# A recommendation tower on one core: first layer packed and run two tiles late, Gram in four column groups, five fields by one-hot

### What does this kernel compute?

```python
# B, N, D = 2048, 32, 256; all float32; tables of 1000, 1250 or 12500 rows
e = jnp.stack([tbl_0[ids[:, 0]], ..., tbl_31[ids[:, 31]]], axis=1)   # B, 32, 256
dots = jnp.einsum('bnd,bmd->bnm', e, e)
z = dots[:, iu, ju]                             # the 496 pairs i < j
h = jnp.concatenate([z, dense_ctx], axis=1)     # B, 512
h = jnp.maximum(h @ W_top1 + b_top1, 0.0)       # 512 x 512
h = jnp.maximum(h @ W_top2 + b_top2, 0.0)       # 512 x 256
y = h @ W_top3                                  # 256 x 1
```

### What was edited?

Five fields go by one-hot instead of four, so a tile takes 27 gathers, and the ring has 20 buffers. Each sample's Gram matrix is a 32x32 matmul of its own, four side by side in the column groups; a step's groups are issued in two portions at successive pairs, and dots are copied per 64 samples. Layer 1 has half the rows: the copies keep columns 16 to 31, the triangle of the first 16 fields goes to `low`, and 15 small DMAs a tile place it in the unused rows of `dots`; the three layers of tile t run in tile t+2. Bias 1 goes with the activation, one 128-column block at a time. The last tile takes no packing: its layer 1 is unpacked with weights of its own, first over 96 samples, then over 32.

```diff
-K = 4
+K = 5
...
-RING = 24
+RING = 20
...
+LAG = 3
+SHARES = [range(0, 4), range(4, 8)]
+UNITS = [(0, 1), (2, 3)]
+LAST_UNITS = [(0, 1), (2,), (3,)]
...
-FIRST_PICK_AT = [3, 6, 9, 12]
-SPLIT_AT = [0, 3, 6, 9]
-PICK_AT = [1, 3, 9, 11]
-LAYER1_AT = [4, 5, 6, 7]
-LAYER2_AT = 10
-LAYER3_AT = 12
+FIRST_PICK_AT = [2, 4, 6, 9, 11]
+SPLIT_AT = [0, 2, 4, 6, 9]
+PICK_AT = [4, 6, 8, 10, 12]
+LAYER1_AT = {0: [0], 1: [1], 2: [2, 3]}
+LAYER2_AT = 5
+LAYER3_AT = 7
+EARLY_LAYER1_AT = {9: [0], 10: [1], 11: [2, 3]}
...
+        def units_before(q):
+            t = (PAIR * q + PAIR - 1) // NGT
+            fresh = q < first_pair(t) + 2
+            return unit_number(t - 1, 0) if fresh and t >= 2 else 0
...
+        def dots_of_quadrant(copy, t, u, q):
+            steps = units_of(t)[u]
+            src = gram_ps[Q * q:Q * q + Q, unit_number(t, u) % 2, 0:GROUPS * len(steps), :].rearrange("p g j -> p j g")
+            here = slice(SS * steps[0] + q, SS * (steps[-1] + 1), 4)
             for jj in range(P // Q):
-                lo = 1 if jj == 0 else 0
-                c0 = Q * (q % SPC) + NJ * jj
-                src = gram_of(s % 2)[Q * q:Q * q + Q, :, c0 + lo:c0 + NJ]
-                dst = dots[Q * jj:Q * jj + Q, t % 2, lo:NJ, SS * s + q:SS * (s + 1):4]
-                last = copy(dst, src.rearrange("p g j -> p j g"))
+                j0 = HALF + NJ * jj
+                last = copy(dots[Q * jj:Q * jj + Q, t % 2, :, here], src[:, j0:j0 + NJ, :])
+            if t < LAST:
+                own = Q * (t % 2)
+                return copy(low[own:own + HALF, :, here], src[0:HALF, 0:HALF, :])
+            for jj in range(P // Q):
+                last = copy(wide[Q * jj:Q * jj + HALF, :, here], src[0:HALF, NJ * jj:NJ * jj + NJ, :])
             return last
...
+                sp.wait_ge(dots_low, unit_number(t + 1, 0))
+                sp.wait_ge(dots_high, unit_number(t + 1, 0))
+                own = Q * (t % 2)
+                for c in range(HALF - 1):
+                    jj, j = divmod(c + 1, NJ)
+                    sp.dma_start(dots[Q * jj + HALF + c + 1:Q * jj + Q, t % 2, j, :],
+                                 low[own + c + 1:own + HALF, c, :]).then_inc(packed[t % 2], 16)
+                sp.dma_start(dots[HALF:Q, t % 2, 0, :], dense_t[:, t * P:(t + 1) * P]).then_inc(packed[t % 2], 16)
...
-                for g in range(GROUPS):
+                for g in groups:
                     for h in range(DH):
-                        for c in range(COLS):
-                            b0 = t % 2 * P + s * SS + 4 * g + SPC * c
-                            x = xt[:, h, b0:b0 + SPC, :].rearrange("p b f -> p (b f)")
-                            w = Q * SPC
-                            last = nc.tensor.matmul(gram_of(s % 2)[w * c:w * c + w, g, :], x, x,
+                        for c in range(4):
+                            x = xt[:, h, t % 2 * P + s * SS + 4 * g + c, :]
+                            last = nc.tensor.matmul(gram_ps[Q * c:Q * c + Q, n % 2, GROUPS * (s - steps[0]) + g, :], x, x,
                                                     start=(h == 0), stop=(h == DH - 1))
-                last.then_inc(multiplied, 1)
+                if s == steps[-1] and groups[-1] == GROUPS - 1:
+                    last.then_inc(multiplied, 1)
...
+            def last_layer1(samples):
+                for b in range(KH):
+                    for j in range(2 * NJ):
+                        x = wide[:, j - NJ, samples] if j >= NJ else dots[:, LAST % 2, j, samples]
+                        last = nc.tensor.matmul(mlp_ps[:, b, samples], w1_last_sb[:, j, b * P:(b + 1) * P], x,
+                                                start=(j == 0), stop=(j == 2 * NJ - 1))
+                last.then_inc(layer1_done, KH)
...
+                    if t >= 2:
+                        for b in LAYER1_AT.get(i, []):
+                            layer1(t - 2, b)
...
-                nc.scalar.activation(h1[:, :], mlp_ps[:, :], ACT.Relu).then_inc(h1_ready, 1)
+                for b in range(KH):
+                    last = nc.scalar.activation(h1[:, b, :], mlp_ps[:, b, :], ACT.Relu, bias=b1_sb[:, b:b + 1])
+                last.then_inc(h1_ready, 1)
```

More of the change, by code:

```diff
@@ L15 @@
 NF = 32
-NJ = 8
+HALF = NF // 2
+NJ = HALF // 4
 STEPS = 4
@@ L53, in dlrm_tower @@
     w1: bass.AP,
+    w1_last: bass.AP,
+    b1: bass.AP,
     w2: bass.AP,
@@ L68, in dlrm_tower, with pairs_of, units_of, unit_number @@
     NQ = NG // PAIR
-    assert DH == 2 and DENSE < Q and KH == 4 and NB2 == 2 and NG % PAIR == 0 and RING % PAIR == 0
-    assert SS == P // FG
+    LAST = NT - 1
+    assert DH == 2 and DENSE == HALF and HALF == 16 and KH == 4 and NB2 == 2 and SS == P // FG
+    assert NG % PAIR == 0 and RING % PAIR == 0 and len(PICK_AT) == len(FIRST_PICK_AT) == len(SPLIT_AT) == K
     def first_pair(t):
         return t * NGT // PAIR
+    def pairs_of(t):
+        return range(first_pair(t), first_pair(t + 1))
     def last_pair(t, s):
         return max(t * NGT + n for n, (s0, _, ns, _) in enumerate(SPANS) if s0 < (s + 1) * SS and s0 + ns > s * SS) // PAIR
-    def pairs_of(t):
-        return range(first_pair(t), first_pair(t + 1))
-    def steps_due(q):
+    def units_of(t):
+        return LAST_UNITS if t == LAST else UNITS
+    def unit_number(t, u):
+        return t * len(UNITS) + u
+    def unit_of(t, s):
+        return [u for u, steps in enumerate(units_of(t)) if s in steps][0]
+    def shares_due(q):
         due = []
@@ L87, in steps_due, with units_done @@
             for s in range(STEPS):
-                at = last_pair(t, s) + 2
+                at = last_pair(t, s) + LAG
                 if t == 0:
                     at = max(at, FIRST_PICK_AT[-1] + 1 + s // 2)
-                if min(at, NQ) == q:
-                    due.append((t, s))
-        return due
+                for k, groups in enumerate(SHARES):
+                    if min(at + (0 if t == 0 else k), NQ) == q:
+                        due.append((t, s, groups))
+        return due
+    def units_done(q):
+        return [(t, unit_of(t, s)) for t, s, groups in shares_due(q)
+                if groups[-1] == GROUPS - 1 and s == units_of(t)[unit_of(t, s)][-1]]
     def picks_due(t, i):
@@ L102, in dlrm_tower, with picks_until @@
     pick_number = {(t, f): n for n, (_, t, f) in enumerate(pick_order)}
+    def picks_until(t):
+        return 1 + max(pick_number[t, f] for f in range(K))
     with ExitStack() as ctx:
@@ L149, in dlrm_tower @@
         consts_loaded = sem("consts_loaded")
-        dense_loaded = [sem(f"dense_loaded{i}") for i in range(2)]
+        packed = [sem(f"packed{i}") for i in range(2)]
+        wide_zeroed = sem("wide_zeroed")
+        last_loaded = sem("last_loaded")
         ident_zeroed = sem("ident_zeroed")
@@ L225, in _ @@
             sp.dma_start(w2_sb[:, :, :], w2.rearrange("(k p) n -> p k n", p=P)).then_inc(consts_loaded, 16)
+            sp.dma_start(b1_sb[:, :], b1).then_inc(consts_loaded, 16)
             sp.dma_start(b2_sb[:, :], b2).then_inc(consts_loaded, 16)
             sp.dma_start(w3_sb[:, :], w3).then_inc(consts_loaded, 16)
[L228 to L236, removed]
+            sp.wait_ge(wide_zeroed, 1)
+            sp.dma_start(wide[HALF:Q, 0, :], dense_t[:, LAST * P:B]).then_inc(last_loaded, 16)
+            for t in range(LAST):
+                if t + 2 < NT:
+                    sp.wait_ge(hot_made, picks_until(t))
+                    sp.dma_start(want[:, t % 2, :, :],
+                                 picked_ids[t + 2:t + 3, :].broadcast_to([P, K * P])).then_inc(want_loaded[t % 2], 16)
                 if t >= 2:
@@ L276, in transpose_pair, with multiply @@
                 last.then_inc(transposed, 1)
[L278 to L286, removed]
-                for g in range(GROUPS):
-                    for h in range(DH):
-                        for c in range(COLS):
-                            b0 = t % 2 * P + s * SS + 4 * g + SPC * c
-                            x = xt[:, h, b0:b0 + SPC, :].rearrange("p b f -> p (b f)")
-                            w = Q * SPC
-                            last = nc.tensor.matmul(gram_of(s % 2)[w * c:w * c + w, g, :], x, x,
+            def multiply(t, s, groups):
+                u = unit_of(t, s)
+                steps = units_of(t)[u]
+                n = unit_number(t, u)
+                if groups[0] == 0:
+                    pairs = last_pair(t, s) + 1
+                    pe.wait_ge(copied_even, (pairs + 1) // 2)
+                    pe.wait_ge(copied_odd, pairs // 2)
+                    if s == 0:
+                        pe.wait_ge(pick_copied, picks_until(t))
+                    if s == steps[0] and n >= 2:
+                        pe.wait_ge(dots_low, n - 1)
+                        pe.wait_ge(dots_high, n - 1)
+                for g in groups:
+                    for h in range(DH):
+                        for c in range(4):
+                            x = xt[:, h, t % 2 * P + s * SS + 4 * g + c, :]
```

(133 more changed lines are left out.)

63 lines of the change are left out of this document (31 added, 32 removed).

### Where does the old version spend its time?

One profiled execution on the slowest core, in us unless ns is written; L12 is line 12 of the kernel. 1 busy time (PEld: TensorE's weight loads), 2 busy tenths in 40 slices (PEclk: granted clock), 3 DMA queues, 4 the chain that ended last, 5 costly groups with the idle time before them and its releaser, 6 DMA issues.

```text
span 622.6 us, 21716 instructions
## 1 busy us (share of the span) xinstructions
PE 569.4 (91%) x9408; PEld 548.7 (88%) x9408; DVE 314.8 (51%) x835; ACT 279.0 (45%) x865; POOL 447.7 (72%) x455
## 2 busy tenths in 40 slices
PE   1566999999999999999999999999999999999886
PEld 1556998999989899898989989899998989899886
DVE  3765645446554544555454455545445554543641
ACT  2533545444434544444454454445445444444552
POOL 6877777777777777777777777777777777777500
PEclk9988999999999999999999999999999999999999
DMA  6684333334343333434333343433334343333300
GB/s 181 215 303 133 112 103 100 106 101 116 100 115 103 107 113 100 115 101 116 106 110 108 99 117 99 118 104 112 105 103 114 102 114 102 106 110 97 92 2 1
DMA packets 26989, 69.43 MB, mean 112 GB/s; under 512 B 8448, under 2 KB 11408, under 8 KB 26768
## 3 DMA queue, kind: packets, MB, share of 16 engines
q0 software_dynamic: 21504, 58.75, 32.9%
q1 hardware_dynamic: 5248, 9.29, 4.8%
q10 hardware_dynamic: 144, 0.01, 0.0%
HBM read 68.01 MB, written 0.01 MB: 109 GB/s over the span
## 4 chain that ended last, share of the span: by engine, by line
PE 89%; DVE 5%; issue 3%; DMA 1%; ACT 1%; POOL 0%; DVEq 0%; ACTq 0%
PE pick_ps L309 27%; PE gram_ps L293 21%; PE mlp_ps L324 19%; PE tr_ps L274 16%; PE mlp_ps L332 5%; PE mlp_ps L339 2%; DVE rest L396 2%; DVE hot L384 1%; DVE parts L398 1%; DMA emb<-tables,rows 1%; DVE dots L210 1%; DVE xt L194 1%; ACT parts L460 1%; ACT xt L454 0%; DMA ids<-idx 0%
## 5 line engine op out<-in xcount | busy, mean ns | idle before, releaser
L260 POOL DMA_INDIRECT emb<-tables,rows x448 | 446.9, 997 | 139.2 <-issue 134.9
L309 PE MATMUL pick_ps<-hot,parts 128*128 128x128 bf16 x3072 | 186.0, 222 | 16.0 <-ACT xt L454 11.2
L309 PEld LDWEIGHTS pick_ps<-hot,parts 128*128 128x128 bf16 x3072 | 178.1, 99 | 20.6 <-issue 14.1
L194 DVE COPY xt<-tr_ps 128x256 f32<-128x256 f32 x224 | 84.5, 419 | 201.4 <-PE tr_ps L274 200.8
L210 ACT COPY dots<-gram_ps 32x64 f32<-32x64 f32 (+1 forms) x512 | 134.8, 263 | 87.5 <-PE gram_ps L293 53.9
L210 DVE COPY dots<-gram_ps 32x64 f32<-32x64 f32 (+1 forms) x512 | 133.4, 261 | 74.1 <-PE gram_ps L293 50.6
L293 PEld LDWEIGHTS gram_ps<-xt 128*64 128x64 f32 x4096 | 125.0, 138 | 27.8 <-issue 27.8
L293 PE MATMUL gram_ps<-xt 128*64 128x64 f32 x4096 | 133.3, 223 | 16.5 <-issue 16.5
L274 PE MATMUL tr_ps<-ident,emb 128*128 128x128 f32 x896 | 129.1, 277 | 14.3 <-DMA emb<-tables,rows 14.3
L324 PE MATMUL mlp_ps<-dots,w_sb 128*128 128x128 f32 x1024 | 126.0, 277 | 3.1 <-DVE dots L210 3.1
L324 PEld LDWEIGHTS mlp_ps<-dots,w_sb 128*128 128x128 f32 x1024 | 119.1, 192 | 4.5 <-DVE dots L210 3.4
(11 more groups left out here) (16 smaller groups left out, 45.4 us busy)
## 6 DMA issues: line engine op xcount, KB each, us to landing
emb<-tables,rows POOLq DMA_INDIRECT x448, 2.8
stage<-picked SPq DMA_DIRECT2D x8, 512.0 KB, 3.8
want<-picked_ids SPq DMA_DIRECT2D x16, 128.0 KB, 3.2
w_sb<-w SPq DMA_DIRECT2D x1, 2048.0 KB, 10.3
w_sb<-w SPq DMA_DIRECT2D x1, 512.0 KB, 11.1
dots<-dense_t SPq DMA_DIRECT2D x16, 8.0 KB
out<-y SPq DMA_DIRECT2D x16, 0.5 KB
ids<-idx SPq DMA_DIRECT2D x1, 210.0 KB, 4.0
```

What stands on the lines that cost most here:

```text
L194: last = copy(xt[:, :, b0:b0 + ns, f0:f0 + nf], src)
L260: nc.gpsimd.indirect_dma_start(out=emb[:, g % RING, :], out_offset=None, in_=tables, in_offset=bass.IndirectOffsetOnAxis(ap=rows[:, g:g + ...
L309: last = nc.tensor.matmul(pick_ps[:, h, :], parts[:, i, f, v, h * P:(h + 1) * P], hot[:, n % 2, v, :], start=(v == 0 and i == 0), stop=(v ...
```

### How fast was the old version?

| what | value |
|---|---|
| median of 3 runs | 627.04 us (625.48 to 629.6) |
| the profiled execution's own time | 625.03 us |
| its span in the trace | 622.6 us |
| PE busy | 569.4 us (91%) |
| POOL busy | 447.7 us (72%) |
| DVE busy | 314.8 us (51%) |
| ACT busy | 279.0 us (45%) |
| granted TensorE clock, mean | 0.995 |

### Did it help?

The edit cost 5.6% of the run time.

| what | before | after |
|---|---|---|
| median | 626.26 us (4 runs) | 663.98 us (4 runs, 656.85 to 668.8) |
| ratio of the two, 95% interval | | 1.0557 [1.0456, 1.0659] |
| the profiled execution's own time, its span | 625.03 us, 622.6 us | 665.16 us, 663.2 us |
| last gather over at | 587.6 us | 610.0 us |
| from there to the end of the span | 35.0 us | 53.2 us |

What follows compares the result with a forecast made beforehand. GpSimd's gathers were taken to set the pace, with TensorE needing nearly as much. Span 622.6 - 21 (fewer gathers) + 12 (start) - 10 (end) = 604 us, some 606 us as time; range 588 to 622 us.

Steps and rivals of the forecast that it cites:

- the three terms: Whole span: minus 21 us for 16 gathers fewer, plus 12 us stall at the start, minus 10 us at the end.
- Gathers set the pace of the steady part: Steady part: 27 gathers of 1.30 us make 35.1 us a tile, against 32 to 35 us for TensorE.
- the Gram would be no dearer: TensorE's Gram: twice the records at half the width, four side by side, no dearer, likely cheaper by up to a third.
- The way to the slower side that I named: TensorE: 32-column records still take 31 ns, Gram doubles, 128 us more, about 720 us; slower by over 1% given 0.10.
- 16 gathers fewer remove 21 us: GpSimd's steady part: 16 gathers fewer at about 1.30 us each, busy and issue together, save 21 us.
- the 32 to 35 that I had allowed: TensorE's work a tile in us, after half of layer 1 goes and a fifth field adds picks.
- 12 us of stall at the start: Start: a fifth table's picks and a ring of 20 that lets gathers run less far ahead stall 12 us.
- the 78 I had: Start: the fifth table's picks end near 78 us, at about 13 us a table.
- An end of 25 us: Behind the last gather: 25 us instead of 35, most of the last layer 1 done while the last dots are copied.

### Why was the prediction wrong?

I forecast 606 us by a span of 622.6 - 21 (16 gathers fewer) + 12 (a longer start) - 10 (a shorter end); the kernel took 664 us. **The main cause** is that what the change added cost more than the saved gathers: the fifth one-hot field stretched the gathers that were left and, with its shorter ring of buffers, held them up at the start, and three additions made the end longer. In the profiled execution the three terms came out at about +3, +20 and +18 us, which is the 40.6 us by which the spans differ. With the fifth field and the shorter ring undone, the three additions of the end left out, and the Gram and the half first layer kept, the kernel took 626.8 us, the same as before (ratio 1.0016 [0.9987, 1.0046]). That run leaves out work a usable kernel must do in some way, so it shows what the pieces cost, not a time that could be had.

- **Gathers set the pace of the steady part: right.** They took 36.2 us a tile after and 36.1 before, though TensorE went from 194.8 to 187.2 us of work in 200. That the Gram would be no dearer was right too: 117.4 us of busy time over the run instead of 133.3, 12% less. The way to the slower side that I named, a Gram of twice the cost, did not happen; the kernel was slower by another way.
- **"16 gathers fewer remove 21 us": this step failed.** I counted gathers at the old price. The mean gather rose from 997 to 1052 ns, 24 us over 432 gathers. The cause is VectorE's one-hots, which hold a gather that starts just behind them (2.02 us instead of 0.95 in the case read). With the one-hots cut to an eighth from tile 2 on, and all else kept, the mean fell to 968 ns and the last gather came 21.6 us earlier. That there are 80 one-hots instead of 64 is the smaller part: each cost 0.33 us of gather time before and 0.55 after. Before, nearly half of them (24 of 52) started together with a gather and cost nothing, and the old mean rested on that; after, 18 of 67 started in the gap between two gathers, where they cost the most. The run with small one-hots took 651.8 us and not less, because TensorE then needed 34.9 us a tile, the upper end of the 32 to 35 that I had allowed, and was further behind at the end (66.7 us behind the last gather instead of 53.2).
- **12 us of stall at the start: too small.** Four waits of GpSimd for a buffer make 22.0 us, some 20 more than it waited before. The mechanism was as said: five tables instead of four are split before tile 0 can go on, and 20 buffers are used up sooner than 24. (From 18.86 to 65 us four tables are 11.5 us each and not 13, but the fifth's picks ended at 79.4 us, near the 78 I had.) With four fields and 24 buffers put back together and nothing else, the kernel took 646.8 us and the last gather ended at 595.1 us instead of 610.0, in spite of 16 more gathers.
- **An end of 25 us: the largest error.** It was 53.2 us, 28 more than I took. I had looked at the last tile's first layer alone, and assumed that most of it would hide behind the copies of its dots. Three things stand in the way. First, tile 14's packing: its 15 transfers are issued one after the other in 11.7 us, and TensorE, in the order of its program, waits 11.1 us for them before the last tile's remaining Gram steps; without them the end was 39.5 us and the kernel took 647.2. Second, two passes of the last first layer load all weights twice and take 16.2 us; in one pass it took 9.8, the end was 46.1 us and the kernel took 652.8. Third, the 2 MB of weights for it are loaded beside the last gathers, and TensorE stands for 4.7 us; without that load the end was 47.4 us and the kernel took 655.5, a gain that the times alone do not set apart from noise. Even with all three left out the end was 34.1 us, so the 25 was out of reach by this way.
- **The clock goes with these pieces.** The granted clock was 1.00 from 100 to 500 us and 0.79 from 600 to 663. After 4.7 us without work, 16 records of layer 1 took 3.4 us at a granted clock of 0.50, and 2.0 at 1.00 where TensorE had been busy: the lower of its two levels, 1.2 GHz, against 2.4. The Trainium skill ("TensorE: Matmul & The Clock Gate", "Why this matters for your kernels") advises against gaps in TensorE's work for this reason; the rows agree. One fall has no gap ahead of it: in the pass over the last 32 samples the clock went to 0.50 while TensorE worked on, and the last tile's layer 2 took 3.80 us. In each of the five traces with two passes it took 3.4 to 3.8 us; with one pass it took 2.05, which is part of what that edit gained.

What stays open: undone alone, the fifth field with its ring, the packing, the second pass and the late load give 17.2, 16.8, 11.2 and 8.4 us, 53.6 together, and all at once 37.2. They overlap, as a TensorE that stops less in one place waits longer in the next. The changed kernel's own times also scatter, from 656.9 to 665.2 us in the three that the ratio goes by. Each of the three runs that changed only the end had its last gather 4 to 6.5 us earlier than the profile of after, and 3.2 to 3.6 us of that were there by the 61st gather, at the start, where none of the edits acts. So the split of the spans, 22.4 us up to the last gather and 18.2 us behind it, is good to some 4 us, and no better split of the 38 us is known. The fifth field and the shorter ring were only undone together. Why the one-hots fall elsewhere among the gathers than they did before was not tested.

### What carries over to other kernels?

Work taken off an engine that is merely busy buys nothing while another one sets the pace: TensorE went from 569 to 531 us of work in the run that kept only the Gram and the first layer, and the time stayed the same. Before trading a unit of the pacing work for work elsewhere, look in the timeline at what a unit costs when the other engine's instruction runs beside it, and at where in the unit that instruction starts, not at its mean. And walk through the last two tiles by themselves: what is hidden by a lag of two tiles in the middle (here 15 small transfers a tile) has nothing to hide behind at the end, and an in-order engine waits for it in front of work that is ready.

### What did the runs show of the hardware?

- A gather takes 0.95 us alone. When VectorE's one-hot, an operation of two SBUF inputs that takes 1.22 us, started in the gap of 0.30 us ahead of it, it took up to about 2 us and ended 0.81 to 0.83 us after the one-hot. When both started within 0.04 us of each other, the gather mostly took its 0.95 us (24 such cases before) and the one-hot, at times, 1.27. The Trainium skill ("SBUF — State Buffer", "Who interferes with whom") says that such a tensor_tensor contends with GpSimd's reads of SBUF, which the trace agrees with. It adds that a probe found tensor_tensor not to stall transfers; here the gathers' instructions on GpSimd are held, and the run with small one-hots shows by what.
- Four fp32 matmuls of 32 columns side by side in the column groups go at 12 ns a record (64 in 0.76 us), two of 64 columns at about 32 ns (64 in 2.08 us).
- An fp32 matmul behind a full 128x128 load of weights takes as long for 32 columns as for 96 or 128: eight records in 1.06 us at a granted clock of 1.00.
- The granted clock can fall while TensorE works without a stop: it went from 1.00 to 0.50 in the pass of 32 columns, in all five traces that have this pass.
- Small transfers of 0.5 to 7.5 KB cost about 0.78 us of the sync queue each to issue (15 in 11.65 us).
